# Gathers of tokens that skip empty slots of expert tiles, in a kernel of two cross-attention and expert layers

## The diff under test

The table now gives 1024 for a slot without a token. In layer 0 the scatter writes 1024 minus the token's number to the zeroed table, and in layer 1 the marks are multiplied by the same; the copy that takes the numbers out of PSUM turns both into 1024 - value, which is the token's number or 1024. The gather has a bound of 895 (`T - 1`) and passes over slots whose number lies above it without an error: their rows of `xg` keep what was in them. Before the first gathers of layer 0 `xg` is set to zero once. The extra columns of the table, for tiles that no loop turn uses, hold 1024 instead of 0. Nothing reads the results of empty slots, before or after.

```diff
+NOBODY = 1024
...
+        awayid = sb("awayid", [P, B])
...
-            last.then_inc(s.const_ready, 1)
+            made.done(last)
+            pool.tensor_scalar(awayid[:], tokid[:], -1.0, float(NOBODY), ALU.mult, ALU.add).then_inc(s.const_ready, 1)
...
                         pool.indirect_dma_start(
                             out=idtab, out_offset=bass.IndirectOffsetOnAxis(ap=L.rowi[:, c:c + 1], axis=0),
-                            in_=tokid[0:S, b:b + 1], in_offset=None).then_inc(s.ids_scattered, 16)
+                            in_=awayid[0:S, b:b + 1], in_offset=None).then_inc(s.ids_scattered, 16)
...
                     pool.indirect_dma_start(
                         out=xg[:, z, :], out_offset=None, in_=L.xrows,
-                        in_offset=bass.IndirectOffsetOnAxis(ap=idcur[:, z:z + 1], axis=0)).then_inc(L.s.gathered[z], 16)
+                        in_offset=bass.IndirectOffsetOnAxis(ap=idcur[:, z:z + 1], axis=0),
+                        bounds_check=T - 1, oob_is_err=False).then_inc(L.s.gathered[z], 16)
...
-                dve.tensor_tensor(tilemarks, tilemarks, tokid[0:S, :].unsqueeze(2).broadcast_to([S, B, L1.NT]), ALU.mult).then_inc(s.marks_ready, 1)
+                dve.tensor_tensor(tilemarks, tilemarks, awayid[0:S, :].unsqueeze(2).broadcast_to([S, B, L1.NT]), ALU.mult).then_inc(s.marks_ready, 1)
...
             def take_ids(L):
                 dve.wait_ge(L.s.ids_ps, 1)
-                dve.memset(L.ids[:, L.NT:], 0)
-                dve.tensor_copy(L.ids[:, 0:L.NT], bank[7][:, 0:L.NT]).then_inc(L.s.ids_ready, 1)
+                if not L.gated:
+                    dve.memset(xg, 0.0)
+                dve.memset(L.ids[:, L.NT:], NOBODY)
+                dve.tensor_scalar(L.ids[:, 0:L.NT], bank[7][:, 0:L.NT], -1.0, float(NOBODY), ALU.mult, ALU.add).then_inc(L.s.ids_ready, 1)
                 dve.wait_ge(L.s.ids_ready, 1)
```

## The computation

```python
# layer 0: 64 experts of width 352, 6 chosen per token, beside a shared expert
probs = softmax(x @ gate_w.T)
topk_w, topk_idx = top_k(probs, 6)
topk_w = topk_w / sum(topk_w)
combine = sum(one_hot(topk_idx, 64) * topk_w[..., None], axis=1)
h = silu(einsum('th,eih->tei', x, experts_w1))
y = einsum('tei,ehi->teh', h, experts_w2)
out = einsum('teh,te->th', y, combine) + shared_out
# layer 1: 8 experts of width 352, gated, only the best one is used
top_vals, top_idx = top_k(x @ router_w.T, 2)
weight = softmax(top_vals)[:, 0]
act = silu(gate) * up
out = combine of (act @ down_w[e].T) for e = top_idx[:, 0]

x = x + xattn0(layernorm(x), ctx, mask)
x = x + ffn0(layernorm(x))
x = x + xattn1(layernorm(x), ctx)
x = x + ffn1(layernorm(x))
```

## The kernel as it stood

| what | us |
|---|---|
| three runs | 1224.49, 1228.34, 1229.6 |
| median | 1228.34 |
| span of the profiled execution, first to last instruction | 1225.6 |
| PE busy | 1017.7 (83%) |
| PE weight loads busy | 744.5 (61%) |
| VectorE busy | 472.9 (39%) |
| ScalarE busy | 323.4 (26%) |
| GpSimd busy | 266.0 (22%) |

### Profiler output for the unedited kernel

One profiled execution on the slowest core, in us unless ns is written; L12 is line 12 of the kernel. 1 busy time (PEld: TensorE's weight loads), 2 busy tenths in 40 slices (PEclk: granted clock), 3 DMA queues, 4 the chain that ended last, 5 costly groups with the idle time before them and its releaser, 6 DMA issues.

```text
span 1225.6 us, 18174 instructions
## 1 busy us (share of the span) xinstructions
PE 1017.7 (83%) x5945; PEld 744.5 (61%) x5945; DVE 472.9 (39%) x1018; ACT 323.4 (26%) x766; POOL 266.0 (22%) x333
## 2 busy tenths in 40 slices
PE   4478789989999999999998697777878678656992
PEld 2244334356777777777776585666757567545881
DVE  3436451331111111111111567666676657552112
ACT  1020000102221222212222266353454535420220
POOL 1100057101111111111111432222313222101112
PEclk9798899989999999999999798888888888877996
DMA  6834823029999999999997624415153251543984
GB/s 227 267 149 173 310 104 94 19 66 330 350 344 341 351 347 339 352 348 344 345 344 240 163 67 105 114 47 123 58 118 94 67 120 39 114 157 99 333 305 137
DMA packets 90035, 246.58 MB, mean 201 GB/s; under 512 B 12028, under 2 KB 24656, under 8 KB 89368
## 3 DMA queue, kind: packets, MB, share of 16 engines
q1 hardware_dynamic: 53536, 164.32, 41.1%
q0 software_dynamic: 15264, 42.44, 12.5%
q10 hardware_dynamic: 21208, 39.48, 8.9%
HBM read 188.58 MB, written 39.14 MB: 186 GB/s over the span
## 4 chain that ended last, share of the span: by engine, by line
PE 61%; DMA 7%; issue 6%; DVE 5%; SPq 4%; ACT 3%; POOL 2%; ACTq 2%; POOLq 0%; DVEq 0%
PE ps L918 20%; PE ps L928 17%; PE ps L1029 5%; PE ps L855 5%; SPq L524 4%; PE ps L996 4%; DMA kk<-area_t 4%; PE ps L1007 4%; DMA area_q<-in_ctxT 2%; ACTq L743 2%; PE ps L1038 1%; PE ps L1096 1%; PE ps L1080 1%; POOL chi L626 1%; PE ps L860 1%
## 5 line engine op out<-in xcount | busy, mean ns | idle before, releaser
L918 PE MATMUL ps<-area_t,area_w 128*128 128x128 f32 (+1 forms) x2160 | 247.3, 275 | 0.0
L918 PEld LDWEIGHTS ps<-area_t,area_w 128*128 128x128 f32 (+1 forms) x2160 | 242.7, 183 | 0.7 <-issue 0.7
L928 PE MATMUL ps<-area_w,area_t 128*128 128x512 f32 (+1 forms) x480 | 219.5, 593 | 0.4 <-issue 0.4
L1265 DVE COPY area_t<-ps 128x512 f32<-128x512 f32 x84 | 58.1, 691 | 374.8 <-PE ps L855 374.6
L585 POOL DMA_INDIRECT area_t<-xrows,idcur x84 | 79.6, 947 | 457.5 <-DVE idcur L1267 380.8
L928 PEld LDWEIGHTS ps<-area_w,area_t 128*128 128x128 f32 (+1 forms) x480 | 85.1, 191 | 77.1 <-issue 77.1
L1080 PE MATMUL ps<-kk,qq 96*112 96x376 f32 x128 | 42.5, 433 | 63.9 <-DMA kk<-area_t 57.8
L703 ACT ACTIVATE area_t<-ps 128x512 f32<-128x512 f32 x80 | 47.8, 597 | 178.9 <-PE ps L928 178.9
L803 ACT ACTIVATE area_h<-ps,nmax 112x375 f32<-112x375 f32 x128 | 72.1, 572 | 83.6 <-DVE nmax L1490 82.5
L996 PE MATMUL ps<-area_h,area_s 128*128 128x448 f32 (+1 forms) x192 | 78.4, 569 | 12.5 <-DVE area_h L1383 11.9
L697 ACT ACTIVATE area_t<-ps 128x256 f32<-128x256 f32 x80 | 30.6, 383 | 213.4 <-PE ps L918 213.3
(11 more groups left out here) (219 smaller groups left out, 1363.0 us busy)
## 6 DMA issues: line engine op xcount, KB each, us to landing
area_w<-in_w SPq DMA_DIRECT2D x70, 704.0 KB, 5.8
area_w<-in_w SPq DMA_DIRECT2D x70, 512.0 KB, 4.5
yrows<-area_t ACTq DMA_DIRECT2D x80, 256.0 KB, 6.0
area_w<-in_w2l SPq DMA_DIRECT2D x70, 192.0 KB, 5.9
kk<-area_t SPq DMA_DIRECT2D x64, 188.0 KB, 6.9
yrows<-zeros ACTq DMA_DIRECT2D x1, 10752.0 KB, 30.3
area_w<-in_gate SPq DMA_DIRECT2D x10, 704.0 KB, 4.9
area_w<-in_up SPq DMA_DIRECT2D x10, 704.0 KB, 7.2
```

The costliest lines, as they stand in the source:

```text
L918: last = pe.matmul(bank[(2, 6)[n] + z][0:w, j * P:(j + 1) * P], w1[:, z, n, c * I + c0:c * I + c0 + w], xgT[:, z, c * P:(c + 1) * P], star ...
L928: last = pe.matmul(bank[4 + z], hT[0:w, z, j * P:(j + 1) * P], rhs, start=(j == 0), stop=(j == 2))
L1265: dve.tensor_copy(xgT[:, z, :], bank[z]).then_inc(L.s.xT_ready, 1)
```

## A guess before measuring

TensorE was taken to set the pace where the change acts, with gather landings hidden. The sum was 1228.3 + 0.8 (memset) - 0.6 (first second-layer gather, last store) = 1228.5 us, between 1223 and 1235.

## On the chip

New time over old: 1.0049, so close to no change.

| | us | runs |
|---|---|---|
| before, in the same session | 1228.34 (1224.49 to 1229.66) | 5 |
| after | 1234.55 (1231.93 to 1235.85) | 5 |

The ratio is 1.0049 with a 95% interval from 1.003 to 1.0068: the changed kernel is slower by 6 us, between 3.7 and 8.4. The span of the profiled execution went from 1225.6 to 1234.1 us. PE's busy time rose from 1017.7 to 1026.1 us, with the same 5945 matmuls, so the same work ran longer. One execution of the kernel before, beside the last three experiments, took 1539.54 us at a mean granted clock of 0.64 and enters no interval.

What follows compares the result with a forecast made beforehand.

Steps and rivals of the forecast that it cites:

- the tile loop gains nothing from lighter gathers: First layer's tile loop: TensorE sets the pace; a landing of 5.9 us is hidden within 10.9 us, a shorter one buys nothing.
- the strongest way to a slower kernel: Bounds check makes gather landings 12 us instead of 5.9; 40 pairs each wait 1.1 us, about 1272 us; slower: chance 0.07.
- the term of the memset: Ahead of the ids, which PE awaits before the shared down-projection: zeroing 1024 words per partition costs 0.8 us, at most 1.1.
- the small gains: On the path: the second layer's first gather and the last store of results get shorter, 0.6 us in the sum.
- The first gather of the second layer: Start of the second layer, 3.50 us in the chain, a well-filled tile: may lose 0.4 us.
- the last store: Last store of results, 2.00 us in the chain: may lose 0.2 us.

Runs made afterwards that it cites:

- the last three experiments: The changed kernel once more (1233.4 us), with two more memsets ahead of the ids (1235.13 us), and with TensorE's ids wait behind the shared down-projection (1228.17 us).

## Afterwards

### Why the prediction was right in its range and 6 us off in its middle

The forecast was 1228.5 us, from 1223 to 1235, and a time within 0.5% of the kernel before with a chance of 0.86. The changed kernel took 1234.55 us, a ratio of 1.0049 with an interval up to 1.0068. Both hold by a hair, and by luck as much as by the argument: the sum lacked the largest effect.

**Right: the tile loop gains nothing from lighter gathers.** The prediction said that TensorE sets the pace there and a gather's landing is hidden. With 9.2 MB fewer moved (246.58 to 237.42 MB) a turn of the loop is made of the same 5.32, 2.58 and 0.44 us, and the loop of 398.5 us stayed between 398.1 and 400.4 us in seven further traces, the longest with one wait of 1.62 us for weights.

**Right: the bounds check makes no gather late.** It was named as the strongest way to a slower kernel, with landings of 12 us, and given little weight. A gather instruction of GpSimd went from 944 to 1000 ns in the median, but the landing from 5.9 to 5.4 us, because fewer rows are fetched. With memset and check but without a skipped row the kernel took 1232.25 us, 2.7 us over the kernel before (0.9 to 4.5), as much as the memset's stretch that it also holds.

**Missed: the term of the memset was mis-sized, as its effect on TensorE's clock was left out.** It was put at 0.8 us, at most 1.1, and that much is its own share: 0.91 us and 0.16 us of issue, 1.07 us. But TensorE waits meanwhile. It had nothing to do for 2.5 us here before the change and kept the full clock; with 3.6 us the granted clock fell to 0.50, 1.2 GHz, for 3.4 us, and the shared expert's down-projection behind the wait took 23.84 instead of 22.14 us, 1.70 us more. The Trainium skill, TensorE: Matmul & The Clock Gate, says in the section "What's actually happening" that "the default state is throttled, and activity releases the throttle"; this trace agrees, with a clock of 1.00 ahead of the longer wait, 0.50 behind it and 1.00 again as TensorE went on working. The stretch from the shared expert's last activation to the first up-projection grew from 37.88 to 40.50 us, so the term was 2.6 us instead of 0.8.

**Missed: the small gains.** The first gather of the second layer was to lose 0.4 us and the last store 0.2 us. They went from 3.50 to 3.34 us and from 2.00 to 2.02 us, 0.14 us together instead of 0.6. The prediction itself called that gather's tile well filled (896 tokens for 8 experts are 112 of 128 slots on average), and the last store is of 256 KB as before. Further traces have 3.34 to 3.54 us for the gather, 3.50 us with no row skipped, so no gain is shown.

**The main cause of the 6 us is the memset ahead of the ids, through the hold that it puts on TensorE.** In the trace it accounts for 2.6 us of them, 1.07 us of waiting and 1.70 us of lower clock, less 0.15 us in the steps behind. Two edits took it away and left bounds check and skipped rows in place. With the memset made by GpSimd the kernel took 1230.39 us, 0.9 us over the kernel before (-0.9 to 2.6) and with 22.14 us for the down-projection; that is 4 to 5 us less than the 4.9 and 6.0 us that the changed kernel measured over it. With the memset where it was, but TensorE's wait for the ids moved behind the down-projection, it took 1228.17 us, 1.6 us under the kernel before (0.2 to 3.1), where the changed kernel beside it took 1233.4; that edit also takes away a wait of the kernel before (2.0 us of the stretch), so the first edit is the cleaner test. The strongest rival, that the skipped rows disturb the arrival of weights, rested on one wait of 1.62 us in the first trace of the changed kernel (0.38 before); a second trace of the same kernel has none.

**What stays open.** The traced part is 2.6 us, while the changed kernel measured 6.0 us (3.7 to 8.4) and once more 4.9 us (3.3 to 6.5) over the kernel before. With the 0.9 us that the rest of the change measured this makes 3.5 us, inside the second interval and just under the first. The memset alone, put into the kernel before, showed the same 23.84 us but only 0.5 us in the time (-1.2 to 2.3; 1.7 us between the medians), less than its own trace. And with memset and check but no skipped row the kernel measured 2.7 us, 2 to 3 us less than the changed kernel. So the effects do not add up to within 2 us, and a cost of the skipped rows beside the memset is not excluded.

In the traces the rest lies in large part where the granted clock is low for longer. The attention, which no edit touches, went from 429.9 to 434.2 us over eight traces, and its same 2324 matmuls kept TensorE busy for 324.2 to 330.3 us (324.9 before, 330.3 changed, at granted clocks of 0.86 and 0.84). The second layer's first up-projection took 11.4 us in the two traced kernels without the bounds check, 12.3 to 12.8 us in five with it and 11.6 us in the sixth; over the 12 us from its start the granted clock was 0.95 before and 0.83 in the changed kernel. The first layer's first up-projection took 6.16 us before, 6.47 us changed, and 7.43 us with the memset made by GpSimd, which by itself is 1.3 us of loss in that trace. Whether the change moves the clock at these places, or whether it falls there anew in each execution, was not shown.

### What to carry to other kernels

Before adding "a microsecond on VectorE", look at who waits for it: where TensorE already idles for a few microseconds, the addition can cost the clock as well, here 1.70 us on top of 1.07. Put such work on an engine that is idle at that time, or move the waiting engine's semaphore to the point where it really needs the result, which here brought the changed kernel to 1.6 us under the kernel before (0.2 to 3.1). And a saving of transfers was worth nothing here, in a loop whose chain holds matmuls alone, though the DMA engines were busy for 1.00 of the stretch from 400 to 500 us. Last, where effects are of 1 to 3 us, read them stage by stage in several traces: twelve or more runs of one kernel spread over 5 to 9 us here.

### What the runs showed of the hardware

- A wait of TensorE of 2.5 us left the granted clock at 1.00 (two traces; in a third the wait was 1.0 us). One of 3.6 us in the same place was followed by 0.50 for 3.4 us (four traces), one of 5.8 us by 0.50 for 6.8 us (one trace). In the four the fall came 0.7 to 1.0 us after the work had begun again, in the fifth while TensorE still waited. Over 235 to 240 us these five traces show 0.66 to 0.68, the other three 1.00.
- What the low clock costs matmuls is half the time that it is low beside them: 1.70 us for 3.4 us, and 2.74 us for some 5.5 us.
- The time of one and the same kernel goes with the granted clock. Of 29 runs of the kernel before on one chip, the seven with a mean clock of 0.908 or more took 1227.8 us on average, the six with 0.902 or less 1231.7 us.
- A gather with a bounds check cost GpSimd 997 to 1000 ns instead of 944 ns, whether rows were skipped or not, and its landing fell from 6.1 us with none skipped to between 5.1 and 5.4 us with them.
